# A two-layer decoder on one core: the loop over the batches written out four times, with counting semaphores and no barrier between batches

## The chip, the cores and the metric

The kernel runs on one core of a Trainium2 chip. The metric is the device time of one execution in microseconds. The kernel before took 1998.97 us (median of 3 runs, 1998.82 to 2003.05).

## The reference

Input is `x`, four sequences (the "batches") of 512 tokens by 128 channels, and a context of 77 tokens by 128 for each. Everything is float32. For each batch, independently of the others, six sublayers run one after the other, each added to its input and layer-normed (layer norm without weights):

```
A  self-attention, 16 heads of 64                      x = LN(x + x + A(x)) 
B  cross-attention to the context, 16 heads of 8       x = LN(x + B(x, ctx))
C  router picks 2 of 8 experts (GELU, width 128)       x = LN(x + C(x))
D  attention, 16 heads, which keeps of each softmax
   only its diagonal entry                             x = LN(x + D(x))
E  attention, 16 heads of 64, keys = context and x     x = LN(x + E(LN(x), LN(ctx)))
F  router picks 1 of 8 SwiGLU experts (width 256)
   plus one shared expert                              x = LN(x + F(x))
```

The four batches share only the weights.

## The kernel before, in words

**Tiling.** One batch is 512 tokens, held as 4 tiles of 128. The kernel is written by hand engine by engine: each of the five queues (SyncE for the DMAs, GpSimd, TensorE, ScalarE, VectorE) has its own program, and semaphores order them. PSUM has 8 banks of 512 floats. The 16 heads of A and E go in 8 pairs. For a pair `p`, TensorE makes the scores of one key tile (`score`), ScalarE takes the exponential (L924), TensorE weighs the values (`weigh`), GpSimd adds up the exponentials over the key tiles (`add_probs`, L405), and VectorE finds the row maxima of the *next* pair (`max_tile`, L1119) and divides (L1127, L1132). Nearly all matmuls are issued through the helper `mm`, so they all carry line 470. The large products use a split of float32 into a high and a low part (three matmuls, `mm3`).

**Setup.** Up to about 50 us the kernel loads and splits the weights and begins attention A for the first batch: values, projections and row maxima of head pair 0 and the projections of pair 1 (L256 to L318).

**The loop.** Then comes `nc.Fori(0, BATCH)`, a loop that the queues execute with registers and branches: the code of one batch is there once and runs four times. Around it: all semaphores of the body must be back at zero for every turn, so the body ends with the end of a block (every queue drains and meets the others, L1354), SyncE clears the semaphores (L1357), a barrier of all engines follows (L1358), and every queue branches back (L1359). The result of a batch, `x1`, is stored by the *first* DMA of the next turn (L335; the first turn stores an `x1` of zeros, and the host gave the batches in the order 1, 2, 3, 0 to match), the last one after the loop (L1360).

**The head of the next batch.** Inside a turn, work of the next batch's attention A is already done beside stages E and F. The code calls it `next_head`: VectorE splits the next `x` (`split_next_x`, L1074); TensorE makes the 8 value products between the last two chunks of E's output projection (`next_values`, L689, called by `beside` at L686, 24 matmuls), then `next_projections` (L697, 6 matmuls), and inside `swiglu_experts` (L810) two more projections (j = 4 and 6), four row-maximum products (j = 8, 10, 12, 14) and four transposes (j = 16). ScalarE and VectorE copy and reduce what these give. In the fourth turn the same work is done again, for a batch that nobody needs.

**The end of a turn.** F ends with the last down projection on TensorE, VectorE adds it (L1233), takes the statistics of layer norm 7 (L1029, L1036, L1040), GpSimd the inverse root (L390), VectorE normalises into `x1` (L1046).

**The start of a turn.** TensorE does the scores of pair 0 with key tile 0, the first row-maximum product of pair 1, and two small products of stage B (`small_heads_kv`). VectorE does `max_tile(1, 0)`, four small operations of B, layer norm 0 of the context (which needs GpSimd once) and `max_tile(1, 1)`. GpSimd does the inverse root of norm 0, waits for the store of `x1`, because it then clears `v_m`, which lies in the same memory (L408, L409), and adds up exponentials.

**stay_warm.** Matmuls whose result nobody reads stand ahead of the layer norms after A, B, C and D (L485); there are none ahead of norm 6, after E, and none at the end of a batch.

Of the kernel before, what the change touches and what calls it, by code (L numbers as in the profile page):

```python
# [6 lines left out]
F32 = mybir.dt.float32  # L7
# [6 lines left out]
P = 128  # L14
# [19 lines left out]
TH = T // HEADS  # L34

def build(nc, a):
    with ExitStack() as ctx:
# [127 lines left out]
        next_head = sigs("next_A", "v_mm v_act qk_mm qk_hi qk_lo max negmax mt mrow")  # L167
        BEGUN = {"A": (4, TT, 1), "E": (0, 0, 0)}
# [14 lines left out]
        def batch_inputs(one):  # L183

            return [(x_in[:], a["x"][one].rearrange("o p t d -> (o p) t d")),
                    (c_in[0:CTX], a["ctx"][one].rearrange("o p d -> (o p) d")),
                    (cT[:], a["cT"][one].rearrange("o p t -> (o p) t"))]

        first_loads += batch_inputs(slice(BATCH - 1, BATCH)) + [(xT_in, a["xT"][BATCH - 1])]
        PLAIN_IN = 16 * len(plain_loads)  # L190

# [4 lines left out]
        def await_count(engine, signal, count):  # L196

            if count > 0:
                engine.wait_ge(signal, count)
# [131 lines left out]
        @block.sync  # L331
        def _(sp):
            one = bass.ds(b, 1)
# [3 lines left out]
            sp.wait_ge(B_["score"], 2 * TT)  # L337
            sp.wait_ge(kept_A, 16)
            sp.wait_ge(kept_E, 16)
            sp.dma_start(att_w[:].bitcast(F32), w_scratch[1]).then_inc(att_in, 16)  # L340
            sp.dma_start(att_wo[:], a["woE"]).then_inc(att_in, 16)

            for i in range(2):
                sp.wait_ge(D_["hi"] if i == 0 else D_["lo"], 1)
                sp.dma_start(q_scratch[0][i].rearrange("x u c t -> c x u t"), qk_hl[i][:, 0:P]).then_inc(D_["scratch0"], 16)
            for i in range(2):
                sp.wait_ge(D_["hi"] if i == 0 else D_["lo"], 2)
                sp.dma_start(k_scratch[0][i].rearrange("x u e c t -> c x (u e) t"), qk_hl[2 + i][:, 0:P]).then_inc(D_["scratch0"], 16)
            for i in range(2):
                sp.dma_start(q_scratch[1][i].rearrange("x u c t -> c x u t"), qk_hl[i][:, P:T]).then_inc(D_["scratch1"], 16)  # L350
            sp.wait_ge(D_["zero"], 1)
            sp.wait_ge(D_["scratch0"], 16 * 4)
            for u in range(4):
                if u == 1:
                    for i in range(2):
                        sp.dma_start(k_scratch[1][i].rearrange("x u e c t -> c x (u e) t"), qk_hl[2 + i][:, P:T]
                                     ).then_inc(D_["scratch1"], 16)
                    sp.wait_ge(D_["scratch1"], 16 * 4)
                if u >= 2:
                    sp.wait_ge(D_["score"], 8 * (u - 1))  # L360
                part, at = min(u, 1), max(u - 1, 0)

                src = q_scratch[part][:, :, at].rearrange("n x c t -> (n x) (c t)")[None].to_broadcast([2, 2 * DB, QW])
                sp.dma_start(qk_parts[u % 2][0:4 * DB].bitcast(F32), src).then_inc(D_[f"qk{u}"], 16)
                for n in range(2):
                    src = k_scratch[part][n, :, at].rearrange("x e c t -> x (e c t)")[None].to_broadcast([2, DB, QW])
                    sp.dma_start(qk_parts[2 + u % 2][2 * DB * n:2 * DB * n + 2 * DB].bitcast(F32), src).then_inc(D_[f"qk{u}"], 16)

            sp.wait_ge(xl_ok, 4)
            sp.dma_start(xT_in, a["xT"][one].rearrange("o p t -> (o p) t")).then_inc(next_x, 16)  # L370
            for dst, src in batch_inputs(one):
                sp.dma_start(dst, src).then_inc(loaded, 16)
            sp.wait_ge(att_in, 32)
            sp.wait_ge(att["E"]["qk_mm"], 2 * PAIRS)
            sp.dma_start(att_w[:].bitcast(F32), w_scratch[0]).then_inc(next_in, 16)
            sp.wait_ge(att["E"]["proj"], 1)
            sp.dma_start(att_wo[:], a["woA"]).then_inc(att_in, 16)
            sp.wait_ge(loaded, 48)
            sp.wait_ge(att_in, 48)
            sp.wait_ge(stored, 16)  # L380
# [3 lines left out]
        def _(pool):  # L384
            def inverse_roots(b, k):

                for half in range(2 if k else 1):
                    rows, t = (P, slice(2 * half, 2 * half + 2)) if k else (CTX, slice(0, 1))
                    pool.wait_ge(var_ok, half_normed(k, half))
                    nc.gpsimd.tensor_tensor(rstd[0:rows, t], veps[0:rows, t], neg_half[0:rows, t], ALU.pow).then_inc(rstd_ok, 1)  # L390


            def add_probs(s, nk, p):

                rows = [P] * TT + [CTX]
                for k in range(1, nk):
                    n = (nk - 1) * p + k - 1
                    first = pt[nk * p % SLOTS] if k == 1 else acc[p % 2]
                    pool.wait_ge(s["prob"], nk * p + k + 1)
                    if k >= 2:  # L400
                        pool.wait_ge(s["padd"], n)
                    elif p >= 2:
                        pool.wait_ge(s["sum"], p - 1)
# [3 lines left out]
            inverse_roots(b, 0)  # L407
            pool.wait_ge(stored, 16)  # L408
            nc.gpsimd.memset(v_m, 0.0).then_inc(B_["vzero"], 1)  # L409
            pool.wait_ge(B_["vzero"], 1)  # L410
            pool.wait_ge(B_["v"], 1)
            for l in range(4):
                ins = nc.gpsimd.tensor_copy(v_m[0:CTX, 4 * l:4 * l + 4, DB * l:DB * l + DB],
                                            v_b[:, TH * l:TH * l + TH].rearrange("p (g d) -> p g d", g=4))
            ins.then_inc(B_["vm"], 1)
            for p in range(PAIRS):
                add_probs(att["A"], TT, p)
            pool.wait_ge(att["A"]["qk_mm"], 2 * (PAIRS - 2))
            pool.wait_ge(B_["ksplit"], 1)
            for x, src in zip(kb, (khB, klB)):  # L420
                nc.gpsimd.memset(x[:, :, CTX:CPAD].bitcast(F32), 0.0)
                ins = nc.gpsimd.tensor_tensor(x[:, :, 0:CTX], src[:, None, :].to_broadcast([P, HEADS, CTX]),
                                              head_mask[:][:, :, None].to_broadcast([P, HEADS, CTX]), ALU.mult)
            ins.then_inc(B_["kb"], 1)
            inverse_roots(b, 1)
            pool.wait_ge(xn_ok, normed(1))
            nc.gpsimd.tensor_tensor(xb.rearrange("p (t d) -> p t d", t=TT), x0[:], rows_w["boB"][:][:, None, :].to_broadcast([P, TT, P]),
                                    ALU.add).then_inc(B_["resid"], 1)
            for n in range(2 * TT):
                pool.wait_ge(B_["rec"], n + 1)  # L430
                nc.gpsimd.tensor_tensor(pb[n % 4], pb[n % 4], rec[:, 8 * n:8 * n + 8][:, :, None].to_broadcast([P, 8, CTX]),
                                        ALU.mult).then_inc(B_["norm"], 1)
            inverse_roots(b, 2)

            pool.wait_ge(C_["gin"], 1)
            nc.gpsimd.tensor_tensor(gl[:], euler[:], gl[:], ALU.pow).then_inc(C_["gexp"], 1)
            pool.wait_ge(xn_ok, normed(2))
            nc.gpsimd.memset(arena_r[:].bitcast(F32), 0.0).then_inc(D_["zero"], 1)
            inverse_roots(b, 3)
            pool.wait_ge(xn_ok, normed(3))  # L440
            nc.gpsimd.tensor_tensor(xd.rearrange("p (t d) -> p t d", t=TT), x0[:],
                                    rows_w["boD"][:][:, None, :].to_broadcast([P, TT, P]), ALU.add).then_inc(D_["resid"], 1)
            for e in range(HEADS):
                pool.wait_ge(D_["prob"], 4 * e + 4)
                if e >= 2:
                    pool.wait_ge(D_["dsum"], e - 1)
                v = ex[e % 2].rearrange("p (i k) -> p i k", k=640)[:, :, 0:P]
                nc.gpsimd.tensor_tensor(dg[e % 2], v, ident[:, None, :].to_broadcast([P, 4, P]), ALU.mult).then_inc(D_["mask"], 1)  # L448
# [11 lines left out]
            inverse_roots(b, 5)  # L460
            for p in range(PAIRS):
                add_probs(att["E"], TT + 1, p)
            inverse_roots(b, 6)
            inverse_roots(b, 7)


# [949 lines left out]
```

## Time and profile before

| | |
|---|---|
| median of 3 runs | 1998.97 us |
| the profiled execution | 1998.74 us |
| its span, first to last instruction | 1997.4 us |
| mean granted TensorE clock | 0.914 of full speed |
| TensorE busy | 1697.2 us, 85% |
| VectorE busy | 1350.2 us, 68% |
| ScalarE busy | 815.0 us, 41% |
| GpSimd busy | 833.0 us, 42% |
| instructions executed | 24299 |
| setup | to about 51 us |
| the four turns | from 51, 535, 1019 and 1507 us |

The span is what the trace shows, the execution's own time lies 1.34 us above it. The times in the timeline views count from the start of the span. "Idle before" is the time for which an engine had nothing to do ahead of the instruction of the row, and what ended it. A group "x6" is six instructions of one kind, with their common busy time.

### The profile page before, as it was taken

The page shows a single profiled execution, that of the slowest core. Times are in us where ns is not written, and L with a number is a line of the kernel's source. Part 1 is how long each engine was busy: PE and PEld are TensorE (multiplying, and loading weights), DVE is VectorE, ACT ScalarE, POOL GpSimd, SP SyncE. Part 2 cuts the span into 40 slices and gives each one's busy share as a digit, 9 for nine tenths or more (in the row PEclk, how much of TensorE's full clock was granted, in tenths as well). Part 3 has the DMA queues.
Part 4 walks back from the last instruction along what each step waited for, and adds up shares of the span by engine and source line. Part 5 has one row for each costly group of instructions (what it writes and reads, how often), then busy time and mean ns, then how long its engine had stood idle before and what let it go on. Part 6 is the DMA issues. An engine that isn't in the chain of part 4 may idle for free. (4 is left out here: it accounts for less than half of the span.)

```text
span 1997.4 us, 24299 instructions
## 1 busy us (share of the span) xinstructions
PE 1697.2 (85%) x9248; PEld 1013.8 (51%) x9248; DVE 1350.2 (68%) x2075; ACT 815.0 (41%) x1379; POOL 833.0 (42%) x526
## 2 busy tenths in 40 slices
PE   3998578999899848999989884899997988589998
PEld 1446436446544635545544572554554456264455
DVE  3785485884596658686559574778656966667855
ACT  3442282543253336353335244544423523534432
POOL 0553261661155336266035432546404543435630
PEclk9999868999899977899989997699998999679999
DMA  8001100010000110001000011000100002100100
GB/s 325 6 1 55 51 33 13 1 64 11 7 1 1 75 42 22 13 1 64 11 7 1 1 75 53 23 1 1 74 1 8 1 1 81 57 13 1 63 12 6
DMA packets 32908, 63.66 MB, mean 32 GB/s; under 512 B 20103, under 2 KB 25864, under 8 KB 30088
## 3 DMA queue, kind: packets, MB, share of 16 engines
q1 hardware_dynamic: 32776, 61.92, 8.8%
q8 instruction: 81, 1.33, 0.3%
q14 instruction: 51, 0.42, 0.1%
HBM read 50.12 MB, written 11.80 MB: 31 GB/s over the span
## 5 line engine op out<-in xcount | busy, mean ns | idle before, releaser
L405 POOL TENSOR_TENSOR arena<-arena 128x1024 f32<-128x1024 f32 x224 | 544.6, 2431 | 411.1 <-ACT arena L924 392.2
L470 PE MATMUL ps<-arena_r 64*128 64x512 f32 (+3 forms) x2752 | 542.2, 436 | 154.5 <-DMA arena_r<-k_scratch 107.7
L470 PEld LDWEIGHTS ps<-arena_r 64*128 64x128 f32 (+2 forms) x2752 | 279.1, 196 | 464.2 <-issue 123.7
L924 ACT ACTIVATE arena<-ps 128x1024 f32<-128x1024 f32 (+1 forms) x288 | 295.0, 1024 | 366.6 <-PE ps L470 366.6
L1119 DVE TENSOR_REDUCE minus_max<-ps 128x2 f32<-128x1024 f32 x224 | 269.6, 1204 | 141.8 <-PE ps L470 141.7
L470 PE MATMUL ps<-arena 128*64 128x512 f32 (+1 forms) x1152 | 298.3, 615 | 0.0
L1127 DVE RECIPROCAL over_sum<-ps 128x256 f32<-128x256 f32 x128 | 221.4, 1740 | 99.5 <-PE ps L470 99.5
L390 POOL TENSOR_TENSOR rstd<-veps,neg_half 128x2 f32<-128x2 f32 (+1 forms) x60 | 40.8, 695 | 489.4 <-DVE veps L1040 489.4
L1276 DVE TENSOR_REDUCE negm<-ps 128x2 f32<-128x1024 f32 x128 | 148.8, 1210 | 89.4 <-PE ps L470 89.4
L981 ACT ACTIVATE arena<-ps,negm 128x512 f32<-128x512 f32 x256 | 171.5, 782 | 89.9 <-DVE negm L1276 89.9
L448 POOL TENSOR_TENSOR arena<-arena,ident 128x512 f32<-128x512 f32 x64 | 81.4, 1272 | 142.7 <-ACT arena L981 142.7
L470 PE MATMUL ps<-keyh,att_w 128*128 128x512 f32 (+1 forms) x320 | 119.2, 425 | 9.7 <-DVE keyl L1056 9.7
L470 PEld LDWEIGHTS ps<-arena 128*64 128x64 f32 (+1 forms) x1152 | 65.6, 136 | 119.9 <-issue 118.6
L470 PE MATMUL ps<-arena_r,lift 64*128 64x512 f32 (+1 forms) x576 | 121.8, 416 | 0.0
L997 ACT ACTIVATE arena<-ps 128x512 f32<-128x512 f32 x72 | 43.0, 598 | 161.7 <-PE ps L470 161.7
L1306 DVE TENSOR_TENSOR arena<-ps,arena 128x512 f32<-128x512 f32 x72 | 49.8, 692 | 83.6 <-ACT arena L997 83.6
L470 PE MATMUL ps<-w1C_h,wqB_h 128*128 128x512 f32 x420 | 105.9, 407 | 0.0
L1132 DVE TENSOR_TENSOR arena<-arena,over_sum 128x512 f32<-128x512 f32 x56 | 96.2, 1718 | 0.3
L470 PEld LDWEIGHTS ps<-w1C_h,wqB_h 128*128 128x128 f32 x420 | 80.4, 196 | 16.8
L470 PEld LDWEIGHTS ps<-keyh,att_w 128*128 128x128 f32 x320 | 63.3, 208 | 37.9 <-issue 18.0
L470 PE MATMUL ps<-key,gateF 128*128 128x512 f32 x144 | 79.8, 637 | 3.1 <-DVE key L1052 3.1
L981 ACT ACTIVATION_READ_ACCUMULATOR arena<-ps,negm 128x1 f32 x256 | 77.2, 302 | 0.0
(213 smaller groups left out, 2388.4 us busy)
## 6 DMA issues: line engine op xcount, KB each, us to landing
att_w<-w_scratch SPq DMA_DIRECT2D x8, 3072.0 KB, 10.6
arena_r<-q_scratch SPq DMA_DIRECT2D x16, 256.0 KB
arena_r<-k_scratch SPq DMA_DIRECT2D x32, 128.0 KB
w_scratch<-arena_r SPq DMA_DIRECT2D x1, 3072.0 KB, 12.3
w_scratch<-att_w SPq DMA_DIRECT2D x1, 3072.0 KB, 21.7
att_wo<-woA_dram SPq DMA_DIRECT2D x5, 512.0 KB, 3.6
att_wo<-woE_dram SPq DMA_DIRECT2D x4, 512.0 KB, 11.9
q_scratch<-arena SPq DMA_DIRECT2D x8, 192.0 KB, 2.8
```

The lines of the kernel that those rows point to most:

```text
L390: nc.gpsimd.tensor_tensor(rstd[0:rows, t], veps[0:rows, t], neg_half[0:rows, t], ALU.pow).then_inc(rstd_ok, 1)
L405: nc.gpsimd.tensor_tensor(acc[p % 2][0:r], first[0:r], pt[(nk * p + k) % SLOTS][0:r], ALU.add).then_inc(s["padd"], 1)
L448: nc.gpsimd.tensor_tensor(dg[e % 2], v, ident[:, None, :].to_broadcast([P, 4, P]), ALU.mult).then_inc(D_["mask"], 1)
L470: return pe.matmul(out, lhsT, rhs, start=start, stop=stop, skip_group_check=True)
L924: nc.scalar.activation(pt[i % SLOTS][0:n].rearrange("p (hh t) -> p hh t", hh=2), ps[0:n, 0:2, :], ACT.Exp).then_inc(s["prob"], 1)
L981: nc.scalar.activation(ex[e % 2][:, T * i:T * i + T], ps[:, 4 * (e % 2) + i, :], ACT.Exp, bias=negm[:, c:c + 1], accum_out=sums[:, c:c + 1 ...
L997: nc.scalar.activation(silu[j % 2], ps[:, 2 * (j % 2), :], ACT.Silu).then_inc(s["silu"], 1)
L1119: v.tensor_reduce(minus_max[:, q, :, 0], ps[:, 6:8, :], AX, ALU.max, negate=True).then_inc(s["negmax"], 1)
L1127: v.reciprocal(over_sum[:, c], ps[:, 3, c]).then_inc(s["recip"], 1)
L1132: v.tensor_tensor(ZT[p], ZT[p], over_sum[:], ALU.mult).then_inc(s["norm"], 1)
L1276: v.tensor_reduce(negm[:, c:c + 2], ps[:, bank:bank + 2, :], AX, ALU.max, negate=True).then_inc(s["negmax"], 1)
L1306: v.tensor_tensor(ht[e % 2][:, c, :], ps[:, 2 * (j % 2) + 1, :], silu[j % 2], ALU.mult).then_inc(s["h"], 1)
```

## The change

The loop is emitted four times in Python, `for b in range(BATCH)`, inside each queue's program. The semaphores are never cleared: `past(signal)` gives what a semaphore has counted in earlier batches (a table says how much each counts per batch; those of the next head count one batch early), and every wait adds it. The block's end, the clearing, the barrier and the branch between the batches are gone. What they had guaranteed and no other wait did is now waited for by itself: TensorE's attention A waits for the last `h` of F and for the next head, `small_heads_kv` for the loads of the batch and the last accumulation of F, the first output chunk for `att_wo`, layer norm 0 for its input, GpSimd for the kept weights. The store of a batch is SyncE's last DMA of that batch and waits for layer norm 7. In the last batch the next head is not done (`if b + 1 < BATCH`). The host keeps the batches in order.

```
+        def past(signal):
+            early = 1 if signal in head_signals else 0
+            return (batch[0] + early) * PER_BATCH[signal.name]
...
-        nc.sync.sem_clear(range(signals[0].num, signals[-1].num + 1))
         nc.all_engine_barrier()
-
-        loop = ctx.enter_context(ExitStack())
-        b = loop.enter_context(nc.Fori(0, BATCH))
         body = ctx.enter_context(ExitStack())
         block = body.enter_context(nc.Block(no_gpsimd_drain=True))
...
-            sp.dma_start(a["out"][one].rearrange("o p t d -> (o p) t d"), x1[:]).then_inc(stored, 16)
-            sp.wait_ge(att["A"]["proj"], 1)
+            for b in range(BATCH):
+                batch[0] = b
+                sp.wait_ge(att["A"]["proj"], past(att["A"]["proj"]) + 1)
...
+                sp.wait_ge(xl_ok, past(xl_ok) + 4)
+                if b + 1 < BATCH:
+                    sp.dma_start(xT_in, a["xT"][b + 1]).then_inc(next_x, 16)
+                    for dst, src in batch_inputs(b + 1):
+                        sp.dma_start(dst, src).then_inc(loaded, 16)
+                    sp.wait_ge(att["E"]["qk_mm"], past(att["E"]["qk_mm"]) + 2 * PAIRS)
+                    sp.dma_start(att_w[:].bitcast(F32), w_scratch[0]).then_inc(next_in, 16)
+                    sp.wait_ge(att["E"]["proj"], past(att["E"]["proj"]) + 1)
+                    sp.dma_start(att_wo[:], a["woA"]).then_inc(att_in, 16)
+                sp.wait_ge(xn_ok, past(xn_ok) + normed(7))
+                sp.dma_start(a["out"][b], x1[:]).then_inc(stored, 16)
...
+            for b in range(BATCH):
+                batch[0] = b
+                inverse_roots(b, 0)
+                if b:
+                    pool.wait_ge(stored, past(stored))
+                nc.gpsimd.memset(v_m, 0.0).then_inc(B_["vzero"], 1)
...
+                if stage == "A":
+                    if b:
+                        pe.wait_ge(F_["h"], past(F_["h"]))
+                    pe.wait_ge(next_head["qk_lo"], 4 * (b + 1))
+                    pe.wait_ge(next_head["mrow"], b + 1)
+                    pe.wait_ge(next_head["v_act"], 2 * TT * (b + 1))
...
-                if beside is not None:
+                if beside is not None and b + 1 < BATCH:
                     beside()
...
             def small_heads_kv(b):
+                if b:
+                    pe.wait_ge(loaded, past(loaded))
+                if b:
+                    pe.wait_ge(F_["acc"], past(F_["acc"]))
...
+                    if more and j in (8, 10, 12, 14):
...
-        nc.sync.sem_clear(range(numbers[0], numbers[-1] + 1))
-        nc.all_engine_barrier()
-        loop.close()
-        nc.sync.dma_start(a["out"][0], x1[:]).then_inc(last_stored, 16)
-        nc.sync.wait_ge(last_stored, 16)
+        nc.sync.wait_ge(stored, 16 * BATCH)
```

## Rows read from the trace of the kernel before

**Rows 1.** Waits, whole span: engine, line, releaser: us in total, times, longest.
```profile
PE ps L470 <- issue: 28.5, 3, 10.4
```

**Rows 2.** Timeline, third boundary: start, us, engine, line, operation [idle before].
```profile
1504.92 1.28 DVE L1046 TENSOR_SCALAR x<-res,mv,rstd 128x128 f32<-128x128 f32 x4 [0.46 <-POOL rstd L390]
...
1512.34 1.65 PE L470 MATMUL ps<-arena_r 64*128 64x512 f32 x6 [10.40 <-issue]
...
1514.88 1.23 DVE L1119 TENSOR_REDUCE minus_max<-ps 128x2 f32<-128x1024 f32 x1 [8.68 <-PE ps L470]
...
1518.19 0.52 POOL L409 MEMSET x<- 128x512 f32 x1
...
1518.54 1.21 DVE L1119 TENSOR_REDUCE minus_max<-ps 128x2 f32<-128x1024 f32 x1
...
1519.39 7.42 POOL L405 TENSOR_TENSOR arena<-arena 128x1024 f32<-128x1024 f32 x3
...
1519.81 0.50 PE L470 MATMUL ps<-arena_r 64*128 64x512 f32 x2 [0.34 <-DVE minus_max L1119]
...
1527.87 0.60 PE L470 MATMUL ps<-arena,ones 128*64 128x512 f32 x2
```

**Rows 3.** Timeline, first and second boundary: VectorE's first operation of a turn.
```profile
540.47 1.23 DVE L1119 TENSOR_REDUCE minus_max<-ps 128x2 f32<-128x1024 f32 x1 [7.07 <-PE ps L470]
...
1025.79 1.23 DVE L1119 TENSOR_REDUCE minus_max<-ps 128x2 f32<-128x1024 f32 x1 [7.58 <-PE ps L470]
```

**Rows 4.** One line's instructions, L335 (the store): DMA to landing.
```profile
DMA to landing us min/median/max: 2.0/3.4/4.5
```

**Rows 5.** Timeline, fourth turn, end of stage E.
```profile
1908.38 3.37 DVE L1127 RECIPROCAL over_sum<-ps 128x256 f32<-128x256 f32 x2 [2.11 <-PE ps L470]
...
1923.14 1.16 PE L470 MATMUL ps<-att_wo,arena 128*128 128x128 f32 x8
...
1926.66 0.69 DVE L1132 TENSOR_TENSOR res<-res,over_sum 128x512 f32<-128x512 f32 x1
...
1929.69 1.05 PE L470 MATMUL ps<-att_wo,res 128*128 128x128 f32 x8
...
1930.78 0.69 DVE L1346 TENSOR_TENSOR res<-ps,x 128x512 f32<-128x512 f32 x1 [3.42 <-PE ps L470]
```

**Rows 6.** Timeline, fourth turn, stage F on TensorE.
```profile
1945.46 1.95 PE L470 MATMUL ps<-downF,arena 128*128 128x128 f32 x16
...
1980.69 1.95 PE L470 MATMUL ps<-downF,arena 128*128 128x128 f32 x16
...
1982.48 1.02 PE L470 MATMUL ps<-key,gateF 128*128 128x512 f32 x2
...
1983.34 1.02 PE L470 MATMUL ps<-key,upF 128*128 128x512 f32 x2
...
1986.35 3.73 PE L470 MATMUL ps<-downF,arena 128*128 128x128 f32 x32
```

**Rows 7.** Windows: stretch and its length, busy of five engines, granted clock, DMA share, GB/s.
```profile
1512.00:1517.00 5.00, 4.66 (x24) 3.18 (x24) 2.05 (x6) 1.74 (x2) 0.00 (x0) 0.60 0.02 5
...
1930.00:1935.00 5.00, 3.15 (x17) 2.11 (x15) 3.40 (x15) 2.93 (x4) 1.39 (x2) 1.00 0.36 105
1935.00:1940.00 5.00, 4.22 (x7) 1.87 (x8) 1.89 (x3) 0.38 (x1) 0.00 (x0) 0.66 0.00 0
```

**Rows 8.** Timeline, the end of the run, and of the setup.
```profile
1993.07 1.27 DVE L1046 TENSOR_SCALAR x<-res,mv,rstd 128x128 f32<-128x128 f32 x4 [0.46 <-POOL rstd L390]
1995.39 0.35 SPq L1360 DMA_DIRECT2D out_dram<-x  x1
...
51.20 1.65 PE L470 MATMUL ps<-arena_r 64*128 64x512 f32 x6 [1.57 <-PEq L322]
```

**Rows 9.** One line's instructions, L1359: duration ns min/median/max, first and last start.
```profile
L1359 PEldq COMPARE_BRANCH  x4: 76/3660/4874, 534.5 to 1995.4; - x4
```

**Rows 10.** The page, part 3, DMA queues: packets, MB, share of 16 engines.
```profile
q8 instruction: 81, 1.33, 0.3%
```

More of the change, by code:

```diff
@@ L198, in await_count @@
             if count > 0:
-                engine.wait_ge(signal, count)
+                engine.wait_ge(signal, past(signal) + count)
         def half_normed(k, half):
@@ L346, in _ @@
[L346 to L367, printed above, removed]
@@ L467, in _ @@
         @block.tensor
         def _(pe):
+            XT = (xh, xl)
+            tok = [slice(P * t, P * t + P) for t in range(TT)]
+            key = [slice(P * k, P * k + P) for k in range(TT)] + [slice(T, KEYS)]
+            rows = [P] * TT + [CTX]
+            heads = [slice(0, DH), slice(DH, P)]
             def mm(out, lhsT, rhs, start=True, stop=True):
@@ new lines, in _ @@
+            for b in range(BATCH):
+                batch[0] = b
+                steps[0] = 0
+                attention(b, "A", TT)
+                link(v.scalar_tensor_tensor(out=res[:], in0=x_in[:], scalar=2.0, in1=tiles(ps[:, 5, :]), op0=ALU.mult, op1=ALU.add))
+                dve.wait_ge(B_["kb"], past(B_["kb"]) + 1)
+                norm(b, 1, res, x0)
+                x_lo(b, 1)
+                small_heads(b)
+                dve.wait_ge(B_["resid"], past(B_["resid"]) + 1)
+                link(v.tensor_tensor(res[:], tiles(YB), tiles(xb), ALU.add))
+                norm(b, 2, res, x1)
+                x_copy(b, 2)
+                x_lo(b, 2, key32[:, 0:T])
+                gelu_experts(b)
+                norm(b, 3, res, x0)
+                x_lo(b, 3)
+                diagonal_attention(b)
+                dve.wait_ge(D_["resid"], past(D_["resid"]) + 1)
+                link(v.tensor_tensor(res[:], tiles(ps[:, 1, :]), tiles(xd), ALU.add))
+                norm(b, 4, res, x1)
+                dve.wait_ge(xn_ok, past(xn_ok) + normed(4))
+                norm(b, 5, x1, x0)
+                dve.wait_ge(xt_mm, past(xt_mm) + 4)
+                v.tensor_scalar(key32[:, T:KEYS], OB[:, 0:CTX], lnE[:, 0:1], lnE[:, 1:2], ALU.mult, ALU.add)
+                dve.wait_ge(xt_mm, past(xt_mm) + 5)
+                v.tensor_scalar(key32[:, 0:T], YB, lnE[:, 2:3], lnE[:, 3:4], ALU.mult, ALU.add).then_inc(key_ok, 1)
+                x_lo(b, 4, key32[:], KPAD)
+                begin_attention(att["E"])
+                attention(b, "E", TT + 1)
+                link(v.tensor_tensor(res[:], tiles(ps[:, 5, :]), x1[:], ALU.add))
+                norm(b, 6, res, x0)
+                x_copy(b, 6)
+                if b + 1 < BATCH:
+                    head_lo(next_head, kl[0], kh[0], 6, 1)
+                    head_lo(next_head, ql[0], qh[0], 4, 2)
+                swiglu_experts(b)
+                norm(b, 7, res, x1)
@@ L1413 @@
     r = run_bass_kernel_spmd(nc, [{k + "_dram": v for k, v in arrays.items()}], core_ids=[0])
-    out = r.results[0]["out_dram"][after]
+    out = r.results[0]["out_dram"]
     return np.ascontiguousarray(out.transpose(0, 2, 1, 3).reshape(BATCH, T, P))
```

675 lines of the change are left out of this document (337 added, 338 removed).

## The prediction

> **What bounds the kernel now.** I first read the waits over the whole span, then the timeline around each of the three boundaries between turns, then the fourth turn's stages E and F, then the windows for the clock. The waits name one group of TensorE with three members, one for each boundary, in which it waited for nothing that the profile shows: 28.5 us together [rows 1]. Within the turns TensorE and the engine it works against stay as they are: the change alters no instruction there, only the numbers in the waits. So the question is what is gained at three boundaries, in the fourth turn, at the end and at the start.
>
> At the third boundary [rows 2] the reader sees the order: VectorE adds the last expert, layer norm 7 ends at 1504.92 + 1.28 = 1506.20; the block's end, the clearing and the barrier follow; TensorE's first matmuls come only at 1512.34, though it had been idle for 10.40 us; VectorE's first maximum starts at 1514.88, idle for 8.68. At the other two boundaries VectorE's idle is 7.07 and 7.58 us [rows 3].
>
> **1. The boundaries.** With the barrier gone TensorE goes on when the last `h` of F is there, which is ahead of its last down products. The scores of pair 0, the first maximum product and the two small products of B need only results that lie ready (the next head was finished at j = 16) and the last accumulation of F, which stands in VectorE's queue ahead of the statistics of layer norm 7. So TensorE's part of the start, 1514.88 - 1512.34 = 2.54 us long at the low clock [rows 2], runs beside layer norm 7 and is over before 1506.20. What is late next is VectorE: its first maximum stands in its queue behind layer norm 7. From there to the second maximum its own chain is 1518.54 - 1514.88 = 3.66 us as before, and TensorE then waited for that maximum (0.34 us idle at 1519.81 [rows 2]). So the gain at a boundary is not TensorE's idle but VectorE's: 8.68 there, and 7.07 and 7.58 at the others. Sum: 23.3 us. It would be less if GpSimd came late. It clears `v_m` 1518.19 - 1514.88 = 3.31 us after VectorE's start and must have the store landed by then. The store can now be issued at the end of norm 7 and lands after 2.0 to 4.5 us, median 3.4 [rows 4], so GpSimd is 0 to 1.2 us late. Its three sums end at 1519.39 + 7.42 = 1526.81 and TensorE reads the total at 1527.87, with 1.06 us to spare [rows 2], so 0 to 0.2 us at a boundary is lost. Against it, at the first boundary TensorE itself was a little behind VectorE at the low clock. I take both together as zero, between -0.6 and +1.0. Removed too, and hidden: the branch and SyncE's register work. The added waits of TensorE (for `h`, the head's three semaphores, the loads, the accumulation) are for events that are over by then; behind them stands all of attention A, so if one were not over its lateness would count in full. The loads of the next batch are issued ahead of stage E, and the landed store of the batch before is read by nothing else early.
>
> **2. The fourth turn, stage F.** Two projections, four maximum products and four transposes go. F is bound by TensorE there: from the first to the last of the seven experts' down products it is 1986.35 - 1945.46 = 40.89 us [rows 6]. One expert without a head operation is down to gate, 1982.48 - 1980.69 = 1.79, and four gate or up products of 1983.34 - 1982.48 = 0.86: 5.23 us, seven of them 36.61. Gain 4.3 us. The other engines don't take over: the chain product, silu, multiplication has a whole expert of slack, and both lose work.
>
> **3. The fourth turn, end of E.** The 24 value products lie between output chunk 6, which ends at 1923.14 + 1.16 = 1924.3, and chunk 7 at 1929.69. Chunk 7 needs VectorE's division, which ends at 1926.66 + 0.69 = 1927.35 [rows 5]. So not 5.4 us are gained but 1929.69 - 1927.4 = 2.3: TensorE waits 3.1 us idle instead. The six products after chunk 7 lie beside layer norm 6 and give nothing. But that work kept TensorE busy. In the turns before, F starts at a granted clock of 0.66 over five microseconds, after 1.00 in the five ahead of them [rows 7]: the fall comes just as F begins, and the low level (1.2 GHz instead of 2.4) lasts some 3.4 us (0.34 missing of 5 us, at half clock). After longer idling, at the boundaries, it lasted about as long from the first matmul on or longer (0.60 over 1512 to 1517 [rows 7]). With two pauses of about 3 us in the fourth turn the clock falls earlier, so chunk 7 (1.05 us) or the transposes may run at half speed, and F's cold start may last up to 1.6 us longer, worth half of that. Cost 0 to 2.3 us, I take 0.8. Net 1.5 us. The split of the next `x`, the eight copies of ScalarE and the 3 MB reload fall away without an effect: VectorE was idle 2.11 us behind its split [rows 5].
>
> **4. The end.** The last store was issued at 1995.39, 1.05 us after the end of layer norm 7 (1993.07 + 1.27) [rows 8]. Now it waits for the norm alone. Gain 1.0 us; its landing stays on the path.
>
> **5. The start.** TensorE waited 1.57 us for the barrier after the clearing [rows 8]. The clearing and the loop's entry go, the barrier stays: 0.3 us, between 0 and 0.6.
>
> **Instruction supply.** The static program is four times as long. The larger of the two queues that bring instructions moved 81 packets, 1.33 MB [rows 10]. The page counts 24299 instructions executed, so that is 55 bytes for each one executed, and four times as many for each one in the static program, if a turn's code had been kept. I read it as: every turn fetched its code anew, and the straight program fetches the same. What was dear is the jump: TensorE's branch took 3.66 us in the median and 4.87 at most, and 0.08 where it fell through [rows 9]. The Trainium skill (Runtime: NRT & Kernel Launch, Instruction fetch mechanics) says the same, that a taken branch outside the window that is held forces a fetch before anything goes on, while straight code is fetched ahead; the trace agrees with the first half, with 3.66 us against 0.08. It would put the gain at TensorE's full stall; the sum above doesn't, as VectorE is later.
>
> The rule of the same skill that speaks against the change is one on the clock (TensorE: Matmul & The Clock Gate, Part 1): idling takes the clock down to half. At the boundaries it is in favour (the low level behind each goes), in term 3 it is against; the trace agrees with 0.66 after 1.00 [rows 7].
>
> **Sum.** 23.3 + 4.3 + 1.5 + 1.0 + 0.3 = 30.4 us. From the profiled execution's own 1998.74 that is 1968.3; the median shown is 0.23 above that execution, so 1968.5 us. The stated terms' bounds (boundaries 22.7 to 24.3, term 3 0 to 2.3, start 0 to 0.6) give 28.0 to 32.5, that is 1966.5 to 1971.
>
> **Rivals.**
> *TensorE's whole stall comes back.* If VectorE's chain at the start turns out to have slack (its maxima are wanted later than I read, since TensorE has scores and weighing to do in between), the gain is 28.5 [rows 1] instead of 23.3: 1963.3. For it: TensorE is the busiest engine. Against: TensorE did wait for the maxima at 1519.81.
> *Cooling and late GpSimd.* The clock falls in the gaps in which TensorE now waits for VectorE at each start. The low level behind a boundary costs about 3.4 us of time at half speed, so 1.7 us each, 5.1 for three: 1973.6. For it: TensorE has some 2 us of idle within 5 us there. Against: it did not fall in 1930 to 1935 with 1.85 us idle out of 5.
> *The boundary hardly gains.* An added wait proves late, say for the store or the loads, and takes the barrier's place: only terms 2 to 5 are left, 7.1 us: 1991.9. Little speaks for it.
> *Slower: the straight code starves TensorE.* If a longer program were fetched worse, a stall as long as the branch's, 3.66 us, would stand at some block ends. Some 60 of the 81 packets [rows 10] belong to the last three batches. It decides from 30.4 / 3.66 = 8 stalls; at 20 the cost is 73 us and the time 2042. Against it: within a turn the code before is straight and fetched anew too, and not one such stall of TensorE stands beside the three at the boundaries [rows 1].
>
> **Chances.** Forecast, 1966 to 1971: 0.62. Whole stall back, 1961 to 1966: 0.16. Cooling, 1971 to 1976: 0.15. Boundary hardly gains, 1976 to 1995: 0.04. Starved, slower: 0.03. Range 1961 to 1976, which leaves out less than 2 in 10 because each of my terms is a difference of small numbers. About 0.2% (4 us) is what a measurement of this kernel can tell from no change: faster 0.96, same 0.01, slower 0.03.
>
> **What would show it.** Right: no idle of TensorE "by issue" near 10 us; VectorE's first maximum of batches 1 to 3 follows layer norm 7 within 0.1 us, and TensorE waits for VectorE once or twice in the first 5 us; the last batch takes 473.6 us from norm 7 to norm 7 (now 1994.34 - 1506.20 = 488.1, less 8.7, 4.3 and 1.5); the experts of the last F follow each other at 5.23 us; the last chunk 7 starts right behind the division, 3 us after chunk 6; the store is issued within 0.1 us of the last norm. Wrong: VectorE idle behind norm 7; a clock of half in the first 10 us of a batch; the time from the last chunk 7 to the first down product longer than before by over 2 us; new idle times by issue inside a batch.

## The result, and the profile after

The changed kernel takes 1970.67 us (median of 4 runs, 1968.17 to 1974.59), the kernel before 1999.16. The ratio is 0.9847 with a 95% interval of 0.9831 to 0.9864, so 1.5% faster. The profiled execution took 1968.39 us, with a span of 1967.0 us, against 1998.74 and 1997.4 before: 30.4 us less span. The prediction had 30.4 us for the profiled execution and 1968.5 us for the median. The medians lie 28.5 us apart.

The page of the changed kernel, its first lines, the granted clock in 40 slices, and the larger instruction queue:

```profile
span 1967.0 us, 23991 instructions
...
PE 1682.9 (86%) x9200; PEld 1002.3 (51%) x9200; DVE 1344.6 (68%) x2065; ACT 806.4 (41%) x1365; POOL 832.4 (42%) x526
...
PEclk9999867999999986899999996789999999679989
...
q8 instruction: 73, 1.20, 0.3%
```

TensorE has 48 instructions less, which are the last batch's next head, and 14.3 us of busy time less. In the slices of 49 us the granted clock is lowest in the 6th, 16th, 25th and 35th (0.6 to 0.7), which lie between layer norms 3 and 4 of the four batches, where nothing was edited; the boundaries, in the 11th, 21st and 31st, are too short to show there. Instruction fetching is as it was per instruction: 1.20 MB for 23991 executed is 50 bytes each, before 55 [rows 10].

The timeline of the changed kernel at the first boundary (start, us, engine, line, operation, idle before):

```profile
530.86 0.97 PE L507 MATMUL ps<-arena_r 64*128 64x512 f32 x6
...
533.92 1.28 DVE L1096 TENSOR_SCALAR x<-res,mv,rstd 128x128 f32<-128x128 f32 x4 [0.46 <-POOL rstd L418]
...
535.11 1.22 DVE L1167 TENSOR_REDUCE minus_max<-ps 128x2 f32<-128x1024 f32 x1
535.22 0.34 SPq L407 DMA_DIRECT2D out_dram<-x  x1
...
536.38 0.79 PE L507 MATMUL ps<-arena_r 64*128 64x512 f32 x2 [2.00 <-DVE minus_max L1167]
...
537.11 1.97 PE L507 MATMUL ps<-arena 128*64 128x512 f32 x4
...
539.01 1.65 PE L507 MATMUL ps<-arena_r 64*128 64x512 f32 x6
...
541.55 1.23 DVE L1167 TENSOR_REDUCE minus_max<-ps 128x2 f32<-128x1024 f32 x1 [1.58 <-PE ps L507]
```

TensorE begins the next batch at 530.86, before the last accumulation and layer norm 7 are done. VectorE's first maximum follows its norm at once (535.11, the records overlap), where it used to stand idle 7.07, 7.58 and 8.68 us [rows 2, 3]. TensorE then waits 2.00 us for that maximum. And here is what the prediction's sum did not have: behind the pause its matmuls run at half speed. Six `score` matmuls take 0.97 us at 530.86 and 1.65 at 539.01, and VectorE, for which TensorE was to wait, waits 1.58 us for TensorE. The windows of the same kernel show the clock (stretch, its length, busy of the five engines, granted clock, DMA share, GB/s):

```profile
531.00:536.00 5.00, 3.10 (x22) 1.83 (x22) 4.37 (x19) 2.05 (x2) 1.37 (x2) 1.00 0.02 3
536.00:541.00 5.00, 4.62 (x16) 2.06 (x16) 3.18 (x10) 0.00 (x0) 3.02 (x7) 0.50 0.15 54
541.00:546.00 5.00, 5.00 (x25) 2.34 (x22) 2.45 (x2) 2.56 (x3) 3.88 (x3) 0.82 0.00 0
```

The clock is at its full 2.4 GHz over the first five microseconds, at 1.2 GHz over the next five. At the other two boundaries the low stretch is shorter (0.66 from 1016 to 1021, and 0.66 from 1494 to 1499). In the last batch the value products are gone (timeline of the changed kernel, TensorE):

```profile
1899.12 1.16 PE L507 MATMUL ps<-att_wo,arena 128*128 128x128 f32 x8
1903.39 1.16 PE L507 MATMUL ps<-att_wo,res 128*128 128x128 f32 x8 [3.11 <-DVE res L1180]
...
1907.76 1.41 PE L529 MATMUL ps<-ident,x 128*128 128x128 f32 x4 [3.21 <-DVE x L1096]
...
1909.95 2.08 PE L507 MATMUL ps<-key,gateF 128*128 128x512 f32 x2 [0.78 <-DVE key L1102]
...
1920.29 1.95 PE L507 MATMUL ps<-downF,arena 128*128 128x128 f32 x16
...
1956.83 3.73 PE L507 MATMUL ps<-downF,arena 128*128 128x128 f32 x32
```

Chunk 7 stands right behind the division now, after 3.11 us of idling, as the prediction had it (3.1). The seven experts from 1920.29 to 1956.83 take 36.54 us (36.61 predicted, 40.89 before [rows 6]).

**Where the 30.4 us come from.** All times in this table are from one event of the timeline to the next, before and after. A turn is cut at the end of layer norm 7; the fifth maximum of a batch is the first of its second group of four, by which both traces run in step again.

```
                                               before            after            gain   predicted
norm 7 to the fifth maximum, boundary 1        18.53             12.90            5.6    7.07
                             boundary 2        18.90             11.82            7.1    7.58
                             boundary 3        20.02             11.81            8.2    8.68
  the three together                                                              20.9   23.3
last batch, E (norm 5 to norm 6)               160.35            158.12           2.2    1.5
last batch, F (norm 6 to norm 7)               59.52             56.20            3.3    4.3
end (last norm 7 to the end of the span)       3.10              2.12             1.0    1.0
start (to VectorE's first maximum)             53.74             53.83            -0.1   0.3
all the rest: stretches with no edit                                              3.1    0
sum                                                                               30.4   30.4
```

The sum is met in part by chance. The terms for the edits come to 27.3. The other 3.1 us are in stretches whose instructions did not change: batch 0 lost 1.7 us (its stage F took 60.85 us instead of 59.56, at a low clock for longer), batch 1 0.1, batch 2 won 3.0, batch 3 1.9. Which of these stretches run at 1.2 GHz changes between executions. The medians on three chips lie 28.5, 35.5 and 30.5 us apart, each more than 27.3; whether the stretches with no edit gain in most executions, one trace of the kernel before can't tell. That is why the runs of one kernel here spread over up to 11 us, and why the experiments below are read by stages and not by their totals alone.

### The profile page after: what moved, and what is told of

It is laid out like the page before. It is cut to its first block, busy times and chain, and to the rows that moved or that the text cites. A ratio compares the mean times of both kernels' runs of the same rounds, so it can differ in the third digit from the quotient of the medians.

```text
span 1967.0 us, 23991 instructions
## 1 busy us (share of the span) xinstructions
PE 1682.9 (86%) x9200; PEld 1002.3 (51%) x9200; DVE 1344.6 (68%) x2065; ACT 806.4 (41%) x1365; POOL 832.4 (42%) x526
## 4 chain that ended last, share of the span: by engine, by line
PE 67%; DVE 11%; ACT 8%; DMA 5%; POOL 3%; issue 3%; SPq 1%; DVEq 0%; POOLq 0%; ACTq 0%
PE ps L507 63%; ACT arena L1028 5%; DMA k_scratch<-arena 3%; DMA arena_r<-k_scratch 2%; POOL rstd L418 1%; PE ps L620 1%; PE ps L784 1%; DVE minus_max L1167 1%; DVE over_sum L1175 1%; ACT arena L969 1%; DVE arena L1247 1%; DVE stats L1078 1%; POOL arena L480 1%; DVE negm L1244 1%; PE ps L529 1%
## 5 line engine op out<-in xcount | busy, mean ns | idle before, releaser
L1180 DVE TENSOR_TENSOR arena<-arena,over_sum 128x512 f32<-128x512 f32 x56 | 100.3, 1792 | 0.3
L507 PEld LDWEIGHTS ps<-downF,arena 128*128 128x128 f32 x576 | 69.3, 192 | 15.3 <-issue 14.6
## 6 DMA issues: line engine op xcount, KB each, us to landing
att_w<-w_scratch SPq DMA_DIRECT2D x7, 3072.0 KB, 10.4
```

The lines of the kernel that those rows point to most:

```text
L507: return pe.matmul(out, lhsT, rhs, start=start, stop=stop, skip_group_check=True)
L1180: v.tensor_tensor(ZT[p], ZT[p], over_sum[:], ALU.mult).then_inc(s["norm"], 1)
```

## The experiments

Each variant starts from the changed kernel. The ratios are to the kernel before.

**The changed kernel again, twice.**

> The changed kernel once more, beside its variants on one chip. Both theories: 1966 to 1976 us. The theory of the phase: the runs spread over several microseconds and a longer one has the lower mean granted clock, since the low level falls on other stretches; the theory that the spread is disturbance: the clock is the same in all and the time isn't.

> The changed kernel beside the two below on one chip. 1967 to 1977 us, and its 0 to 7 us of spread go with the granted clock, as in the runs of the kernel before (1996.6 us at 0.918, 2005.8 at 0.912).

1967.67 us (7 runs, 1967.05 to 1977.32; ratio 0.9829, 0.9813 to 0.9846) and 1970.02 us (5 runs, 1967.68 to 1973.19; ratio 0.9846, 0.9828 to 0.9865). In the first of the two, the five runs from 1967.1 to 1968.8 us had a mean granted clock of 0.914 to 0.919, those of 1975.0 and 1977.3 us 0.913. The runs of the kernel before beside them went from 1996.6 us at 0.918 to 2005.8 at 0.912. So the slow ends have the low clock in both kernels, though not run by run. In the traces the same code of batch 0, from its first maximum to its layer norm 7, takes 481.4, 481.5 and 480.3 us in three executions of the changed kernel, and 484.4 in the next variant, which does not touch it.

The first of these two executions also has one boundary at which the clock did not fall. At its third one TensorE waits the same 2.00 us, and the windows are:

```profile
1492.00:1497.00 5.00, 4.71 (x37) 3.37 (x35) 3.78 (x20) 1.02 (x1) 1.15 (x2) 1.00 0.01 3
1497.00:1502.00 5.00, 2.69 (x16) 1.06 (x14) 4.13 (x13) 1.29 (x2) 1.58 (x6) 1.00 0.14 52
1502.00:1507.00 5.00, 4.31 (x23) 2.40 (x24) 3.09 (x3) 2.29 (x3) 4.86 (x5) 1.00 0.00 0
```

There the fifth maximum comes 11.24 us after layer norm 7. At the other eight boundaries of the three executions the clock falls, and it comes after 11.8 to 13.5 us. So the low clock makes the difference, with no instruction changed.

**The next head in the last batch too: terms 2 and 3 undone.**

```
-                if beside is not None and b + 1 < BATCH:
+                if beside is not None:
...
-                    h, more = next_head, b + 1 < BATCH
+                    h, more = next_head, True
```

The loads for it fetch batch 0 again; the other conditions on `b + 1 < BATCH` go likewise.

> The next head's work is done in the last batch too, on inputs nobody needs. My theory: terms 2 and 3 go, the last batch's stages E and F take 8.5 and 59.5 us again as in the other batches, and the whole is 5.5 us slower than the changed kernel (2.2 in E, 3.3 in F by the two traces). Rival: the 16 us less of the last batch are partly from a luckier clock, then it is slower by 3 us or less.

1977.86 us (5 runs; ratio 0.9876, 0.9860 to 0.9893), 10.2 us above the changed kernel on that chip. In the last batch E took 160.35 us and F 59.49, against 158.12 and 56.20: 2.2 and 3.3 us, 5.5 together, to the tenth what was expected. The other 4.7 us are outside these two stages. In the profiled executions the largest are in batch 0 (484.4 us against 481.5), at the start of the last batch (fifth maximum after 12.96 us instead of 11.24) and at the end, where the last store took 2.99 us to land instead of 2.02. So the total alone would have ascribed nearly twice its worth to the next head.

**A block's end per batch: barrier without the jump.**

```
+        for turn in range(BATCH):
             body = ctx.enter_context(ExitStack())
             block = body.enter_context(nc.Block(no_gpsimd_drain=True))
...
-            for b in range(BATCH):
+            for b in (turn,):
```

> Straight code and counting semaphores, but the block ends after each batch: every queue drains and meets the others there; no clearing and no branch. It tells the barrier from the jump. If the jump (TensorE's branch of 3.66 us in the median) made most of the idle time, VectorE's first maximum starts about 3.5 us after layer norm 7 (drain and barrier 1, TensorE's first matmuls at the low clock 2.5), against 7.1 to 8.7 before and -0.1 now, and the kernel is 8 to 11 us slower than the changed one. If the barrier made most of it, the maximum starts 6 to 8 us after the norm, and the kernel is 18 to 23 us slower.

1987.5 us (6 runs; ratio 0.9917, 0.9896 to 0.9939). The timeline of this kernel at the first boundary:

```profile
534.05 1.28 DVE L1097 TENSOR_SCALAR x<-res,mv,rstd 128x128 f32<-128x128 f32 x4 [0.46 <-POOL rstd L419]
...
536.89 1.65 PE L508 MATMUL ps<-arena_r 64*128 64x512 f32 x6 [5.83 <-PEq L1408]
...
539.43 1.23 DVE L1168 TENSOR_REDUCE minus_max<-ps 128x2 f32<-128x1024 f32 x1 [4.10 <-PE ps L508]
```

TensorE starts 1.56 us after the norm's end (535.33) and not 4.5 to 6.1, and VectorE's idle is 4.10 us, at the others 3.69, against 7.07 to 8.68 with the loop. Of the 4.10, 1.56 is drain and barrier and 2.54 TensorE's first work at the low clock. So what this kernel no longer has, the clearing, the second barrier behind it and the branch with its refetch, made 3.0 to 5.0 us of each boundary, and the block's end and the cold start the rest: here the theory of the jump holds, 3.5 expected. The branch's own record of 3.66 us in the median [rows 9] suggests that it is most of this; the three were not taken away one by one. The total does not: it is 19.8 us above the changed kernel. At the fifth maximum the boundaries account for 9.9 us of it (15.97, 15.02 and 15.43 us against 12.90, 11.82 and 11.81). The rest is again outside, for instance in stages A and B of the last batch. The fastest of the six runs, 1977.8 us, lies 10.1 above the changed kernel, where the stages put it; why most of its runs have so much more is open.

**Warm matmuls in the 2 us pause.**

```
                     score(p, 1)
+                    if b and nk == TT and p == 0:
+                        stay_warm(8, 2)
                     if ahead:
                         max_tile(p + 1, 1)
```

> Eight matmuls whose result nobody reads stand in the 2 us gap in which TensorE waits for VectorE's first maximum of batches 1 to 3. My theory for the 2.4 us missing at the boundaries: the clock falls there. Then the low level goes from the first 10 us of a batch, the fifth maximum comes 11.3 us after layer norm 7 (now 11.8 to 12.9), and the whole gains 1 to 3 us. Rival: TensorE's order of work (weighing and the third score after the second maximum product) makes the loss, then the warm matmuls give nothing or cost up to 0.5 us each.

1975.21 us (5 runs; ratio 0.9867, 0.9850 to 0.9883). The windows of this kernel over the same stretch of the first boundary:

```profile
531.00:536.00 5.00, 4.71 (x32) 3.21 (x32) 3.78 (x19) 1.97 (x2) 1.37 (x2) 1.00 0.00 0
536.00:541.00 5.00, 4.00 (x21) 1.78 (x19) 3.80 (x10) 1.10 (x2) 2.40 (x7) 1.00 0.14 54
```

The clock stays up where it was 0.50, and the fifth maximum comes 11.23, 11.25 and 11.25 us after layer norm 7 at the three boundaries, against 12.90, 11.82 and 11.81. So 2.8 us come back there: 20.9 + 2.8 = 23.7, against the 23.3 predicted. The term's mechanism was right, and what it lacked was the clock. (The third boundary of the repeat above has the same 11.24 us without a matmul added.) As a whole this variant was no faster than the changed one; it stood 7.5 us above it on that chip. Batch 0, in which nothing differs, took 484.4 us, and batch 2 487.2 (484.6 and 477.9 in two executions of the changed kernel), with E and F of that batch at 163.5 and 60.7 us. Those are the stretches without an edit once more. One of them goes with the warm starts each time: from the fifth maximum to layer norm 2, so over stages A and B, the three batches take 141.6, 142.7 and 141.7 us, and 139.9 to 140.1 in the profiled execution of the changed kernel shown above (140.0, 141.6 and 142.8 in the repeat on this chip). More on this at the last two variants.

**Warm matmuls in the last batch.**

```
                     beside()
+                elif beside is not None:
+                    stay_warm(12, 1)
...
-                transpose_x(b, 6, x0, 0)
+                transpose_x(b, 6, x0, 0 if b + 1 < BATCH else 6)
```

> In the last batch twelve matmuls whose result nobody reads stand in the place of the value products, and six in that of the next projections. My theory: the 1.0 us that F's gain (3.3 us by the trace) lies below the 4.3 predicted is the low clock at F's start; with the clock kept up F of the last batch takes 55.2 us from norm 6 to norm 7 (now 56.2), E no more than now (158.1 from norm 5 to norm 6). Rival: the low level at F's start comes by other causes (each batch has it), then F stays at 56 us or more.

1968.66 us (5 runs; ratio 0.9839, 0.9819 to 0.9859). This variant and the next three ran on a chip without a set of the changed kernel, so their totals are set against its ratios elsewhere, 0.9829 to 0.9847. F of the last batch took 56.27 us, E 158.21: nothing gained, the rival's outcome. Six matmuls leave a pause of 1.82 us ahead of the transposes, and the clock in the window over it is 0.70. The next variant shows that six were too few, and that the rival's cause is not it.

**Warm matmuls ahead of F, in every batch, eight of them.**

```
-                transpose_x(b, 6, x0, 0)
+                transpose_x(b, 6, x0, 8)
```

> Eight matmuls whose result nobody reads stand ahead of the transposes of stage F in every batch, where TensorE idles some 2 us. Theory of the clock: F starts at the low level because of that gap; it goes, and norm 6 to norm 7 takes 57.7 to 58.0 us instead of 59.3 to 60.9 in batches 0 to 2, the whole gains 4 to 8 us. Rival: the low level stems from the wait for the copy behind the transposes or from the small transposes themselves, then nothing is gained.

1964.87 us (5 runs; ratio 0.9824, 0.9801 to 0.9847). The windows of this kernel at the start of F in batch 0:

```profile
471.00:476.00 5.00, 4.15 (x18) 2.69 (x16) 3.93 (x17) 2.46 (x3) 1.39 (x2) 1.00 0.31 105
476.00:481.00 5.00, 4.98 (x18) 2.83 (x19) 2.47 (x5) 1.19 (x2) 0.00 (x0) 1.00 0.00 0
```

And those of the changed kernel:

```profile
468.00:473.00 5.00, 3.71 (x20) 2.84 (x19) 2.19 (x11) 3.58 (x6) 0.67 (x2) 1.00 0.31 103
473.00:478.00 5.00, 3.65 (x7) 1.73 (x8) 3.09 (x7) 0.63 (x1) 0.71 (x2) 0.65 0.00 2
478.00:483.00 5.00, 5.00 (x15) 2.56 (x14) 0.89 (x2) 1.19 (x2) 0.00 (x0) 0.66 0.00 0
```

F takes 57.91, 57.91, 57.92 and 53.57 us in the four batches, against 60.85, 59.34, 59.31 and 56.20. The theory of the clock holds, and its rival falls: the wait for the copy (0.78 us) and the transposes are still there. The variant also shows term 2 by itself: with the clock up, F of the last batch is 57.92 - 53.57 = 4.35 us shorter than the one before it; predicted were 4.3. In the changed kernel 1.0 of that was eaten by a longer cold start behind the pauses of 3.11 and 3.21 us (granted clock 0.57 from 1904 to 1909 and 0.50 from 1909 to 1914). Filling the first pause alone, and part of the second, did not shorten it (the variant before). The sum over F is 8.4 us less. The whole is lower by less: its median lies 2.8 to 5.8 us below the three medians of the changed kernel, and the intervals overlap.

**VectorE's first maximum ahead of layer norm 7.**

```
+                if b + 1 < BATCH:
+                    e = att["A"]
+                    dve.wait_ge(e["max"], past(e["max"]) + PER_BATCH[e["max"].name] + 1)
+                    v.tensor_reduce(minus_max[:, 0, :, 0], ps[:, 6:8, :], AX, ALU.max, negate=True).then_inc(e["negmax"], 1)
                 norm(b, 7, res, x1)
```

(and `max_tile(1, 0)` of the next batch is left out of its old place).

> VectorE does the first row maximum of the next batch ahead of layer norm 7 of this one. Theory that VectorE's queue bounds the start: the amount of its work is the same, so its second maximum comes at the same distance from the last accumulation, and only the low clock behind the 2 us gap goes: the third maximum comes 1 us earlier, the fifth 0.6 to 1.7 us earlier, the whole gains 1 to 4 us. Rival, TensorE bounds it: the gain is the whole wait of 2.0 us at each of three boundaries, 6 us.

1975.5 us (4 runs; ratio 0.9873, 0.9850 to 0.9896): not faster. Its timeline at the first boundary:

```profile
540.94 0.79 PE L507 MATMUL ps<-arena_r 64*128 64x512 f32 x2 [3.79 <-DVE minus_max L1167]
541.66 1.97 PE L507 MATMUL ps<-arena 128*64 128x512 f32 x4
```

Counted from the last accumulation of F, the second maximum came 0.5 us later (8.32 us against 7.80), as the amount of work on VectorE is the same and it first waits 0.56 us for TensorE. TensorE's pause of 2.00 us is gone, but it now gets ahead of VectorE and has its waiting in one piece of 3.79 us; behind it the four weighing matmuls again take 1.97 us, and the fifth maximum comes 1.5 to 2.6 us later than in the changed kernel. Both theories had a gain here; both missed that the pause only moves, and grows.

**Layer norm 0 at the end of stage A.** VectorE's call of `norm(b, 0, ...)` and its wait go ahead of the last `reciprocal`, GpSimd's `inverse_roots(b, 0)` behind its last `add_probs` of A.

> Layer norm 0 of the context (needed only in stage E) goes from VectorE's first microseconds of a batch to the end of stage A, where VectorE waits for TensorE anyway. If VectorE's chain bounds the start, as the prediction said, the second maximum comes 1.9 us earlier in each of the four batches and the whole gains 4 to 8 us. If TensorE bounds it, the maxima from the third on come as now and nothing is gained.

1976.5 us (4 runs; ratio 0.9876, 0.9852 to 0.9899). The second maximum comes 1.97 to 2.02 us after layer norm 7 instead of 3.56: VectorE's chain does bound it. At the first boundary the fifth is 2.9 us earlier (9.97; 13.01 and 11.54 at the others, where the clock was low), but from there to layer norm 1 it takes 102.11 us instead of 100.34. So norm 0 is not hidden at the end of A either; it costs 1.7 to 1.8 us there in each of batches 1 to 3, about the 1.6 us by which the second maximum came earlier. Half the expectation holds, and the gain is given back.

**The two places together, and the last pause.** The eight warm matmuls at the starts and the eight ahead of F; and the same with `stay_warm(12, 1)` for the last batch's value products.

> Both warm stretches together: eight matmuls nobody reads in the 2 us gap at the start of batches 1 to 3, and eight ahead of the transposes of F in every batch. If the low clock at these two places is what the changed kernel still loses, the fifth maximum comes 11.24 us after layer norm 7 and F takes 57.9 us (53.6 in the last batch) in every batch, and the whole is 5 to 9 us faster than the changed one. Rival: the clock falls elsewhere instead, in stages A, B, D or E, and takes back more than half of it.

> As the one before, and twelve matmuls nobody reads where the last batch had the value products. If the low level in the last batch's pause costs anything (term 3 took 0.8 us for it), norm 5 to norm 6 of the last batch falls from 158.2 to 157.4 to 158.0 us; if the pause costs nothing, it stays at 158.1 to 158.2.

1960.97 us (5 runs, 1960.44 to 1963.79; ratio 0.9799, 0.9780 to 0.9817) and 1960.84 us (5 runs, 1960.46 to 1962.07; ratio 0.9798, 0.9780 to 0.9815). The changed kernel on the same chip had 1970.02 (1967.68 to 1973.19), so the runs do not even touch: 9 us less, with 56 and 68 matmuls nobody reads added (eight at each of three starts, eight ahead of each F, and twelve more in the second).

```profile
span 1959.3 us, 24127 instructions
...
PE 1692.5 (86%) x9268; PEld 1013.1 (52%) x9268; DVE 1344.5 (69%) x2065; ACT 805.6 (41%) x1365; POOL 832.1 (42%) x526
```

That is the page of the second of them. The fifth maximum comes 11.23 to 11.25 us after layer norm 7 at all boundaries, F takes 57.91 to 57.93 us and 53.58 in the last batch. But the rival came too, and takes back half in the profiled executions. Stages A and B of batches 1 to 3 (fifth maximum to layer norm 2) take 141.5 to 141.7 us in both variants, and 139.9 to 140.0 in the changed kernel's execution on this chip: 5.0 us lost, against 2.7 won at the starts and 7.2 in F. The windows just ahead of layer norm 1 of batch 1 show where the clock fell, in the second variant and in the changed kernel:

```profile
636.00:641.00 5.00, 4.21 (x15) 3.65 (x16) 2.90 (x13) 0.00 (x0) 0.32 (x1) 0.66 0.00 0
...
638.00:643.00 5.00, 3.50 (x19) 3.05 (x20) 3.61 (x13) 0.00 (x0) 0.28 (x1) 1.00 0.01 3
```

All nine batches with a warm start, in three kernels, have this low stretch, and so have two of the nine in the changed kernel's three executions, one of them the batch whose start stayed warm by itself. Summed over the three batches, A and B take 424.8 us in both variants and 426.0 with the warm starts alone, against 419.8, 424.3 and 419.8 in the executions of the changed kernel. So filling the pause at the starts gives some 3 us there and loses about as much in A and B, and what these variants gain they owe to F. Why the clock falls there when it did not at the start is open.

Norm 5 to norm 6 of the last batch is 158.22 us with the last pause filled, and was 158.12 in the changed kernel. In the first of the two variants it was 159.13, but from chunk 7 to the end of norm 6 all three take 5.25 us, so that difference lies ahead of the pause: the pause itself costs nothing in E. The two variants are the best versions of the study, 2.0% below the kernel before.

## Why the prediction was right or wrong

*Boundaries, 23.3 us.* The mechanism was right up to the second maximum: not TensorE's idle is regained but VectorE's, whose first maximum came 7.2, 7.7 and 8.8 us closer to the norm (predicted 7.07, 7.58, 8.68), and its chain to the second takes 3.66 us as before. The step that failed is the next one, "So the gain at a boundary is not TensorE's idle but VectorE's": it puts what follows the second maximum at nothing. From there to the fifth it takes 9.3, 8.3 and 8.2 us, against 7.8, 7.7 and 7.7 before and 7.7 with warm matmuls, as TensorE runs at the low clock and VectorE waits for it. The term measured 20.9 at the fifth maximum, below its bound of 22.7. The text had the falling clock only as a rival that takes 5.1 us; it took 2.8, by the variant with warm matmuls. One of the prediction's own signs of being wrong, a clock of half in the first 10 us of a batch, did appear. The argument against that rival, that 1.85 us of idle out of 5 had left the clock at 1.00, was read from the wrong stretch: in the very next five microseconds it was 0.66 [rows 7], as it is here at 0.50 after a stretch with 1.90 us idle.

*GpSimd and the store.* The store landed after 2.0 to 2.2 us, and GpSimd was not late. Right.

*The last batch, F, 4.3 us.* Right at a constant clock (4.35 in the variant, 36.54 us for seven experts against 36.61). The changed kernel kept 3.3.

*The last batch, E and the cold start behind it, 1.5 us.* The pieces were sized 2.3 and -0.8, and measured 2.2 and -1.0 (the part by which F fell short). Together 1.2 instead of 1.5; in the table above the loss stands under F.

*The end, 1.0,* measured 1.0: SyncE issues the last store 0.08 us after the norm (1964.83 to 1964.91). *The start, 0.3,* measured -0.1, and can't be told: the first maximum came at 52.5 and 52.2 us in the two repeats, so the setup varies by more than the term.

*Instruction supply.* No idle time of TensorE "by issue" stands in the list of waits any more; before it was 28.5 us [rows 1]. The rival of starving fell, and so did the one of TensorE's whole stall, since VectorE's chain was really wanted (TensorE waits 2.00 us for it, and with norm 0 moved the maxima came earlier). The Trainium skill (Runtime: NRT & Kernel Launch, Instruction fetch mechanics) says that a taken branch to code that is not held costs a fetch before execution goes on, and straight code is fetched ahead; the trace before agrees with the branch's 3.66 us [rows 9], and the variant with one barrier and no branch has 3.0 to 5.0 us less idle of VectorE per boundary, the clearing and the second barrier included.

*The sum.* Terms of 27.3 us instead of 30.4, in which the boundaries' 2.4 us are the larger miss, and 3.1 us from stretches without an edit, which the prediction had put at zero with no range of its own. That the two cancel in this execution is luck. Without the 3.1 the profiled execution would have stood near 1971.5. The medians of the three sets, 1967.7, 1970.0 and 1970.7 us, lie within the range of 1961 to 1976; single runs reached 1977.3.

## What to carry to other kernels

The loop boundary with its barriers and branch cost a drain, a stall at the jump and a cold TensorE here, and writing the loop out removed all three, but the gain goes only as far as the engine that comes next late, here VectorE. Look for the new, shorter pause that TensorE then has. Filling a pause can pay: eight matmuls nobody reads ahead of each F were worth 1.4 to 2.9 us every time. But follow the clock beyond the place: the same eight at the three starts gave 2.8 us in all, and about as much was lost in the stages behind. The reordering of VectorE's work only moved the waiting. And where the granted clock changes level from run to run, compare stretch by stretch between events; totals ascribed 10 us to an edit that is worth 5.5 in its two stages.

## What the runs showed of the hardware that was not expected

The clock falls after smaller pauses than the 8.8 to 10.4 us of the old boundaries: 2.00 us of waiting within a stretch in which TensorE was busy 3.10 of 5 us was followed by a clock of 0.50 for the next five. It is not so each time: of nine such boundaries in three executions of the changed kernel, one kept 1.00 throughout. The Trainium skill (TensorE: Matmul & The Clock Gate, 🎯 Why this matters for your kernels) advises against long idle gaps of TensorE between bursts of matmuls, as these take the clock to half; the traces agree, and show the fall behind a pause of 2.00 us, which is shorter than the gaps that the page warns of. And the low clock lands on different stretches in different executions: batch 0 with the same code took between 479.7 us (the kernel before) and 484.4 us. Taking a low stretch away at one place brought one at another: with the starts of batches 1 to 3 at 1.00, all nine of these batches had a low stretch ahead of layer norm 1.
